# Reordering the opening of a three-layer GNN kernel: the first adjacency tile ahead of an x tile, three weight folds ahead of the first aggregation

## The chip, the cores and the metric

The kernel runs on one core of one Trainium2 chip. The metric is the device time of one execution in microseconds (us), the median over several runs. A profile is one further execution of the same program.

## What is computed

Three layers of a gated graph network with shared GRU weights run over 128 graphs of 128 nodes and 128 features. The input is normalised first and added back at the end:

```python
h = jnp.maximum(_layernorm(x, axis=-1), 0.0)
x = x + _L0_gnn_ref(h, adj, weight, w_ih, w_hh, b_ih, b_hh)
# _L0_gnn_ref:
A = (adj != 0).astype(x.dtype)
for i in range(3):
    m = jnp.einsum('bnd,de->bne', h, weight[i])
    aggr = jnp.einsum('bst,bsd->btd', A, m)
    h = _gru_cell(aggr, h, w_ih, w_hh, b_ih, b_hh)   # r, z, n gates
```

## The kernel before, in words

Four graphs make a tile of 128 x 512 (`TILE`), four tiles make a batch, and there are eight batches. One step `t` is one tile of one layer; a batch has 12 steps. The order of work is written out by hand on every engine, with semaphores between them: a head (`HEAD`) written out step by step, a loop over the middle batches (`BODY`), and a `TAIL`. In `slot(kind, b, t)` each engine does its part of step `t` and some preparation for later steps: loading x, its layer norm, casting the adjacency, and transposing.

Arithmetic is split in two float16 halves ("hi" and "lo"), so a product is three matmuls (lines 340 to 342): hi times hi, hi times lo, lo times hi. For a step, TensorE (PE) aggregates (`aggregate`, line 356, eight 128 x 128 matmuls per tile), then multiplies with the gate weights: r, z and n from the aggregate (`wgi`) and from the state (`whh`). ScalarE (ACT) copies the aggregate's hi half out of PSUM (`agg_hi`, line 510) and does the sigmoids (514, 525) and the tanh (530). VectorE (DVE) makes the lo half (`agg_lo`, 688), the product of r with the state's n part (`reset`, 737, which waits for r and which PE's last n product waits for) and the new state (`new_state`, 724 and 732). GpSimd (POOL) multiplies z with the state (920) and makes the state's lo half (901). SyncE (SP) issues nearly all transfers; the transpose of the new state for the next layer (`turn`, 271) is one of them.

The weight of each layer is multiplied once with the input gate weights (`fold(l)`, line 421, in float32). `fold(0)` needs the first part of the packed weights (`wih_loaded`); `fold(1)` and `fold(2)` need its last part, columns `W_NEXT_AT:PACKED`, 128 KB (`next_loaded`). ACT copies the folded weights out: `wgi_hi(0)` (583), `copy_folded(1)` and `(2)` (587).

The opening, in the order of each queue, is what matters here:

- SP issues x of tile 0 (two pieces), half of tile 1's x, the first weights, adjacency 0, the last weights, and adjacency 1. ACT's own queue issues the other pieces of x 0 and x 1, the `whh` weights and x of tile 2.
- PE runs 12 warm-up matmuls (`keep_warm`, 427), `fold(0)`, four more warm-up matmuls, the aggregation of step 0, `fold(1)`, `fold(2)`, and then `hidden_r(0, 0)` and `slot(HEAD, 0, 0)`.
- DVE casts adjacency 0 (`head_cast`, 675) by comparing it with zeros, in a tile of 512 zeros in PSUM: adjacency 0 and 1 use `n_ps[:, 1, :]`, later ones `fold_ps`, which is set to zero after the folded weights were read (839). Then it takes the statistics of x 2 (`head_stats(2)`, 768), makes `split_wgi`, `agg_lo(0, 0)`, `head_first_lo(1)`, `head_cast(1)`, `head_stats(3)`, `head_moments(3)` and `reset(0, 0)`, in this order.
- ACT normalises tile 1 and 2 (`head_norm`, 461) with the results of POOL (`shift`, 871), with `agg_hi(0, 0)` and both `copy_folded` between them.

The next batch's x tiles 1 and 2 are loaded by SP between the first two transposes of the new state, that of step 0 and that of step 1.

Of the kernel before, what the change touches and what calls it, by code (L numbers as in the profile page):

```python
# [5 lines left out]
P = 128  # L6
QUAD = 4
# [34 lines left out]
SECOND = {  # L42
    STATS_AT: (2, 4, 5, 7), MOMENTS_AT: (3, 5, 6, 8),
    NORM_AT[0]: (4, 6, 7, 9), NORM_AT[1]: (5, 7, 8, 10), NORM_AT[3]: (6, 8, 9, 11),
# [41 lines left out]
def gnn_program(nc, x, x_t, adj, packed, out):  # L86
# [10 lines left out]
    with ExitStack() as ctx:  # L97
# [3 lines left out]
        def psum(name, shape, dtype=f32):  # L101
            return ctx.enter_context(nc.psum_tensor(name, [P, *shape], dtype))

        def sem(name):
            return ctx.enter_context(nc.semaphore(name))
# [39 lines left out]

        fold_ps = psum("fold_ps", [TILE])

        x_loaded = [sem(f"x_loaded{j}") for j in range(TILES)]
# [28 lines left out]

        warm_made, relu_made, head_zero, head_normed, head_hi, head_lo = (
            sem("warm_made"), sem("relu_made"), sem("head_zero"), sem("head_normed"),
            sem("head_hi"), sem("head_lo"))  # L180
# [15 lines left out]
        def folded(l):  # L196
            return (fold_ps, z_ps, normed_ps[:, 0, :])[l][:, 0:GATES * P]

# [30 lines left out]
        def parts_to(j):  # L229

            return QUAD + j
# [14 lines left out]
        def _(sp):  # L246
# [58 lines left out]
            load_adj(0, 0)  # L305
            sp.dma_start(w_raw[:, W_NEXT_AT:PACKED], packed[:, W_NEXT_AT:PACKED]).then_inc(next_loaded, 16)
            load_adj(0, 1)
# [9 lines left out]
            turn_into_hT(2)  # L317
            load_x(1, 0)
            sp.wait_ge(head_lo, parts_to(3))
            turn_into_hT(3)  # L320
            for t in range(2):
                slot(HEAD, 0, t)
            load_x(1, 1)
            for t in range(2, FIRST):
                slot(HEAD, 0, t)
# [10 lines left out]
        def _(pe):  # L336
# [33 lines left out]
            def hidden_n(kind, b, t):  # L370
                l, j = layer_tile(t)
                wait(pe, h_ready, steps_to(b, t - 2))
                if kind == HEAD and t == 1:

                    pe.wait_ge(adj_ready[1], 1)
                if final(kind, t):
                    for part in range(2):
                        product(half_n(part), whh, hT[:, l, j, :, half(part)], 2)
                else:
                    product(n_ps[:, t % 2, :], whh, hT[:, l, j], 2)  # L380

            def slot(kind, b, t, late=False, first=False):

                if live(kind, t):
# [4 lines left out]
                    if first:  # L389
                        product(n_ps[:, t % 2, :], whh, hT[:, l, j], 2).then_inc(head_hidden, 1)  # L390
                        pe.wait_ge(fold_copied, 1)
                    wait(pe, z_ready, steps_to(b, t - 1))
# [37 lines left out]
            keep_warm(WARM)  # L430
            pe.wait_ge(wih_loaded, 16)
            fold(0)
            keep_warm(WARM_FOLDED)
            aggregate(HEAD, 0, 0)
            pe.wait_ge(next_loaded, 16)
            fold(1)
            fold(2)
            pe.wait_ge(wlo_ready, 1)
            hidden_r(0, 0)
# [18 lines left out]
        def _(act):  # L458
# [134 lines left out]
            act.dma_start(w_raw[:, WHH_AT:W_NEXT_AT], packed[:, WHH_AT:W_NEXT_AT]).then_inc(whh_loaded, 16)  # L593
            act.dma_start(x_nat[:, 2, :], x_dram[0, 2]).then_inc(x_loaded[2], 16)
            act.wait_ge(const_made, 3)
# [51 lines left out]
        def _(dve):  # L647
# [15 lines left out]
            def first_lo(b, j):  # L663
                dve.wait_ge(first_hi_ready, made_to(b, j))
                nc.vector.tensor_tensor(nat[:, 0, j, 1, :], normed_ps[:, j % 2, :], nat[:, 0, j, 0, :],
                                        ALU.subtract).then_inc(first_lo_ready, 1)

            def head_cast(j):

                if j < 2:  # L670
                    dve.wait_ge(head_zero, 1)
                else:
                    dve.wait_ge(zero_made, 1)
                dve.wait_ge(adj_loaded[j], 16)
                nc.vector.tensor_tensor(adj16[:, j, :, :].rearrange("p q t -> p (q t)"), adj_raw[:, j, :],  # L675
                                        n_ps[:, 1, :] if j < 2 else fold_ps[:, :], ALU.not_equal).then_inc(adj_ready[j], 1)

            def cast_adj(b, j):

                dve.wait_ge(zero_made, 1)  # L680
                dve.wait_ge(agg_made, steps_to(b - 1, TURNS + j))
                dve.wait_ge(adj_loaded[j], loads_to(b))
                nc.vector.tensor_tensor(adj16[:, j, :, :].rearrange("p q t -> p (q t)"), adj_raw[:, j, :],
                                        fold_ps[:, :], ALU.not_equal).then_inc(adj_ready[j], 1)

# [125 lines left out]
            nc.vector.memset(aggT[:, 1, 1, :], 0.0).then_inc(warm_made, 1)  # L811
            nc.vector.memset(n_ps[:, 1, :], 0.0).then_inc(head_zero, 1)
            head_stats(0)
# [5 lines left out]
            for q in (QUAD - 1, *range(QUAD - 1)):  # L819
                head_first_tile_lo(q)  # L820
            split_lo(0, whh, w_raw[:, WHH_AT:WHH_AT + GATES * P])
            head_cast(0)
            nc.vector.tensor_tensor(bias_rz[:, :], w_raw[:, BIAS_AT:BIAS_AT + 2],
# [13 lines left out]
            reset(0, 0)  # L837
            dve.wait_ge(wlo_ready, 2)
            nc.vector.memset(fold_ps[:, :], 0.0).then_inc(zero_made, 1)
            head_first_lo(2)  # L840
# [170 lines left out]
```

## Time and profile before

| | us |
|---|---|
| median of 3 runs | 432.69 |
| lowest and highest of them | 432.67, 433.83 |
| the profiled execution | 434.01 |
| its span (first to last instruction) | 432.2 |
| PE busy | 424.7 |
| POOL, ACT, DVE busy | 344.8, 342.7, 329.9 |
| share of the 16 DMA engines, SP's queue | 55.3% |

The span is the time within the profile; 1.8 us of the profiled execution lie outside it. Busy time is the time in which an engine executed; the granted clock of PE was 1.00 over the whole span. Times below are counted from the start of the span.

### The profile page before, as it was taken

How to read it: one execution, taken by the hardware profiler on the slowest of the kernel's cores; microseconds unless marked ns; L12 is line 12 of the kernel's file. 1: busy time of each engine (PE TensorE's matmuls, PEld its weight loads, DVE VectorE, ACT ScalarE, POOL GpSimd, SP SyncE). 2: the span in 40 equal slices, each digit the busy share in tenths (PEclk: the TensorE clock that was granted, in tenths of full speed). 3: DMA queues.
4: the chain of work that ended last, by engine and by line, in shares of the span. 5: the costliest groups of instructions: out<-in, count | busy, mean ns of one | idle time of the engine just before them, and what ended most of it. 6: DMA issues, size and time to landing. Idle time of an engine off the chain costs nothing.

```text
span 432.2 us, 8310 instructions
## 1 busy us (share of the span) xinstructions
PE 424.7 (98%) x2530; PEld 215.6 (50%) x2530; DVE 329.9 (76%) x707; ACT 342.7 (79%) x621; POOL 344.8 (80%) x373
## 2 busy tenths in 40 slices
PE   7999999999999999999999999999999999999995
PEld 3445555555454545454545454545454545454543
DVE  7878898778777778787878777878787778676665
ACT  6978987888788877888878887888877888776764
POOL 3898798778987799868998689886899778976465
PEclk9999999999999999999999999999999999999999
DMA  7587753784348743586435863369542874344432
GB/s 212 136 165 191 167 138 89 197 205 96 121 115 193 182 100 94 133 211 153 110 104 146 217 136 101 97 167 215 110 115 78 192 210 78 99 96 104 92 76 73
DMA packets 120981, 59.59 MB, mean 138 GB/s; under 512 B 103552, under 2 KB 104832, under 8 KB 120960
## 3 DMA queue, kind: packets, MB, share of 16 engines
q1 hardware_dynamic: 120096, 58.48, 55.3%
q10 hardware_dynamic: 864, 0.86, 0.6%
q8 instruction: 10, 0.16, 0.2%
q14 instruction: 11, 0.09, 0.1%
HBM read 25.76 MB, written 8.39 MB: 79 GB/s over the span
## 4 chain that ended last, share of the span: by engine, by line
PE 92%; DMA 2%; ACT 2%; POOL 1%; DVE 1%; issue 0%; SPq 0%; POOLq 0%; DVEq 0%; ACTq 0%
PE agg_ps L356 10%; PE r_ps L342 9%; PE r_ps L341 9%; PE r_ps L340 9%; PE n_ps L340 9%; PE n_ps L342 9%; PE n_ps L341 9%; PE z_ps L341 9%; PE z_ps L342 9%; PE z_ps L340 9%; DMA adj_raw<-in_adj 1%; DMA nat<-hT 1%; ACT normed_ps L461 1%; POOL p_buf L920 0%; ACT r_buf L514 0%
## 5 line engine op out<-in xcount | busy, mean ns | idle before, releaser
L920 POOL TENSOR_TENSOR p_buf<-z_buf,h 128x512 f32<-128x512 f32 x96 | 121.1, 1262 | 5.2 <-ACT z_buf L525 3.9
L724 DVE SCALAR_TENSOR_TENSOR n_ps<-z_buf,n_ps 128x512 f32<-128x512 f32 x95 | 66.1, 696 | 74.8 <-ACT n_ps L530 74.4
L901 POOL TENSOR_TENSOR hT<-h,hT 128x512 f16<-128x512 f32 x64 | 74.1, 1158 | 59.4 <-ACT hT L536 58.6
L530 ACT ACTIVATE n_ps<-n_ps,w_raw 128x512 f32<-128x512 f32 x95 | 62.9, 662 | 44.0 <-PE n_ps L342 44.0
L514 ACT ACTIVATE r_buf<-r_ps,bias_rz 128x512 f32<-128x512 f32 x95 | 65.3, 687 | 23.5 <-PE r_ps L342 20.5
L688 DVE TENSOR_TENSOR aggT<-agg_ps,aggT 128x512 f16<-128x512 f32 x96 | 65.8, 686 | 16.2 <-ACT aggT L510 15.9
L737 DVE SCALAR_TENSOR_TENSOR n_ps<-n_ps,bias_hn,r_buf 128x512 f32<-128x512 f32 x95 | 71.6, 753 | 1.1 <-ACT r_buf L514 0.5
L732 DVE TENSOR_TENSOR h<-p_buf,n_ps 128x512 f32<-128x512 f32 x94 | 64.5, 686 | 3.7 <-POOL p_buf L920 0.5
L525 ACT ACTIVATE z_buf<-z_ps,bias_rz 128x512 f32<-128x512 f32 x95 | 65.0, 684 | 1.6
L356 PEld LDWEIGHTS agg_ps<-adj,nat 128*128 128x128 f16 x768 | 50.8, 98 | 25.1 <-DVE adj L675 1.7
L510 ACT ACTIVATE aggT<-agg_ps 128x512 f16<-128x512 f32 x96 | 56.3, 587 | 7.5 <-PE agg_ps L356 6.9
L356 PE MATMUL agg_ps<-adj,nat 128*128 128x128 f16 x768 | 58.6, 219 | 1.9 <-DVE adj L675 1.2
L461 ACT ACTIVATE normed_ps<-x_nat,shift,rstd 128x128 f32<-128x128 f32 x124 | 55.8, 455 | 1.4 <-POOL shift L871 1.4
L909 POOL TENSOR_TENSOR x_out<-h,x_out 128x512 f32<-128x512 f32 x30 | 38.1, 1271 | 6.3 <-DVE h L732 6.3
L536 ACT ACTIVATE hT<-h 128x512 f16<-128x512 f32 x64 | 39.8, 622 | 3.7 <-DVE h L732 3.7
L875 POOL TENSOR_TENSOR h<-hT 128x512 f32<-128x512 f16 x32 | 37.1, 1158 | 0.0
L340 PE MATMUL r_ps<-hT,whh 128*128 128x512 f16 x96 | 36.4, 379 | 0.0
L341 PE MATMUL r_ps<-hT,whh 128*128 128x512 f16 x96 | 36.4, 379 | 0.0
L342 PE MATMUL r_ps<-hT,whh 128*128 128x512 f16 x96 | 36.4, 379 | 0.0
L342 PE MATMUL r_ps<-aggT,wgi 128*128 128x512 f16 x96 | 36.4, 379 | 0.0
L340 PE MATMUL r_ps<-aggT,wgi 128*128 128x512 f16 x96 | 36.4, 379 | 0.0
L341 PE MATMUL r_ps<-aggT,wgi 128*128 128x512 f16 x96 | 36.4, 379 | 0.0
(120 smaller groups left out, 815.2 us busy)
## 6 DMA issues: line engine op xcount, KB each, us to landing
adj_raw<-in_adj SPq DMA_DIRECT2D x32, 256.0 KB, 3.0
x_out<-in_x_t SPq DMA_DIRECT2D x32, 256.0 KB, 2.9
out<-x_out SPq DMA_DIRECT2D x31, 256.0 KB, 2.2
x_nat<-in_x SPq DMA_DIRECT2D x29, 256.0 KB, 3.0
nat<-hT SPq DMA_TRANSPOSE x64, 3.1
hT<-nat SPq DMA_TRANSPOSE x32, 3.1
w_raw<-in_packed SPq DMA_DIRECT2D x1, 256.0 KB, 4.1
x_nat<-in_x ACTq DMA_DIRECT2D x1, 256.0 KB, 6.0
```

What stands on the lines that cost most here:

```text
L340: nc.tensor.matmul(ps, w[:, 0, cols], h[:, 0, :], start=first, stop=False, skip_group_check=onto)
L341: nc.tensor.matmul(ps, w[:, 0, cols], h[:, 1, :], start=False, stop=False, skip_group_check=onto)
L342: return nc.tensor.matmul(ps, w[:, 1, cols], h[:, 0, :], start=False, stop=last, skip_group_check=onto)
L356: last = nc.tensor.matmul(agg_ps[:, q * P:(q + 1) * P], nat[:, l, j, part, q * P:(q + 1) * P], adj16[:, j, q, :], start=(part == 0), stop= ...
L514: nc.scalar.activation(r_buf[:, t % 2, :], r_ps[:, :], ACT.Sigmoid, bias=bias_rz[:, 0:1], scale=1 / WSCALE).then_inc(r_ready, 1)
L525: nc.scalar.activation(z_buf[:, t % 2, :], z_ps[:, :], ACT.Sigmoid, bias=bias_rz[:, 1:2], scale=1 / WSCALE).then_inc(z_ready, 1)
L688: nc.vector.tensor_tensor(aggT[:, t % 2, 1, :], agg_ps[:, :], aggT[:, t % 2, 0, :], ALU.subtract).then_inc(agg_lo_ready, 1)
L724: nc.vector.scalar_tensor_tensor(n_ps[:, p, :], z_buf[:, p, :], 1.0, n_ps[:, p, :], ALU.subtract, ALU.mult).then_inc(q_ready, 1)
L732: nc.vector.tensor_tensor(target, p_buf[:, p, :], n_ps[:, p, :], ALU.subtract).then_inc(h_ready, 1)
L737: nc.vector.scalar_tensor_tensor(n_ps[:, t % 2, :], n_ps[:, t % 2, :], bias_hn[:, :], r_buf[:, t % 2, :], ALU.add, ALU.mult).then_inc(rgh_ ...
L901: nc.gpsimd.tensor_tensor(hT[:, l + 1, j, 1, :], h32[:, l + 1, j, :], hT[:, l + 1, j, 0, :], ALU.subtract).then_inc(lo_ready, 1)
L920: made = nc.gpsimd.tensor_tensor(p_buf[:, p, cols], z_buf[:, p, cols], h32[:, l, j, cols], ALU.mult)
```

## The change

It does seven things.

1. The last weights move from the sixth place of SP's queue to the fifth of ACT's, and x 2 moves from ACT's fifth place to SP's sixth, right behind adjacency 0.
2. On PE, `fold(1)` and `fold(2)` with their wait for the last weights, and then the four warm-up matmuls, stand ahead of the first aggregation. `fold(1)` goes to `n_ps[:, 1, :]` instead of `z_ps`.
3. The zeros become the 128 columns of `fold_ps` that no fold writes, set once at the start of DVE's work; `fold(0)` waits for it. All casts of DVE compare with these, broadcast over the four graphs. The two fills of 512 columns go.
4. DVE waits for `whi_ready` 2 (ACT's copy of the first folded weights) ahead of the first cast.
5. PE's wait for `fold_copied` 1 moves from `slot(HEAD, 0, 0)` to `hidden_n` of step 1, where it takes the place of the wait for the cast of adjacency 1.
6. The next batch's x 1 is loaded right after its x 0, ahead of the transpose of tile 3, and no longer after the first state's transpose.
7. The next batch's x 2 is loaded in slot 3 instead of slot 2.

```diff
 SECOND = {
-    STATS_AT: (2, 4, 5, 7), MOMENTS_AT: (3, 5, 6, 8),
+    X_LOAD_AT: (None, None, 3, 5), STATS_AT: (2, 4, 5, 7), MOMENTS_AT: (3, 5, 6, 8),
...
         fold_ps = psum("fold_ps", [TILE])
+        zeros = fold_ps[:, GATES * P:TILE]
...
-            return (fold_ps, z_ps, normed_ps[:, 0, :])[l][:, 0:GATES * P]
+            return (fold_ps, n_ps[:, 1, :], normed_ps[:, 0, :])[l][:, 0:GATES * P]
...
             load_adj(0, 0)
-            sp.dma_start(w_raw[:, W_NEXT_AT:PACKED], packed[:, W_NEXT_AT:PACKED]).then_inc(next_loaded, 16)
+            load_x(0, 2)
             load_adj(0, 1)
...
             load_x(1, 0)
+            load_x(1, 1)
             sp.wait_ge(head_lo, parts_to(3))
             turn_into_hT(3)
-            for t in range(2):
-                slot(HEAD, 0, t)
-            load_x(1, 1)
-            for t in range(2, FIRST):
+            for t in range(FIRST):
                 slot(HEAD, 0, t)
...
                 if kind == HEAD and t == 1:
 
-                    pe.wait_ge(adj_ready[1], 1)
+                    pe.wait_ge(fold_copied, 1)
...
                         product(n_ps[:, t % 2, :], whh, hT[:, l, j], 2).then_inc(head_hidden, 1)
-                        pe.wait_ge(fold_copied, 1)
...
             pe.wait_ge(wih_loaded, 16)
+            pe.wait_ge(zero_made, 1)
             fold(0)
-            keep_warm(WARM_FOLDED)
-            aggregate(HEAD, 0, 0)
             pe.wait_ge(next_loaded, 16)
             fold(1)
             fold(2)
+            keep_warm(WARM_FOLDED)
+            aggregate(HEAD, 0, 0)
...
-            act.dma_start(x_nat[:, 2, :], x_dram[0, 2]).then_inc(x_loaded[2], 16)
+            act.dma_start(w_raw[:, W_NEXT_AT:PACKED], packed[:, W_NEXT_AT:PACKED]).then_inc(next_loaded, 16)
...
+            def not_zero(j):
+                return nc.vector.tensor_tensor(adj16[:, j, :, :], adj_raw[:, j, :].rearrange("p (q t) -> p q t", q=QUAD),
+                                               zeros.unsqueeze(1).broadcast_to([P, QUAD, P]), ALU.not_equal)
...
-            nc.vector.memset(n_ps[:, 1, :], 0.0).then_inc(head_zero, 1)
+            nc.vector.memset(zeros, 0.0).then_inc(zero_made, 1)
...
             split_lo(0, whh, w_raw[:, WHH_AT:WHH_AT + GATES * P])
+
+            dve.wait_ge(whi_ready, 2)
             head_cast(0)
...
             reset(0, 0)
-            dve.wait_ge(wlo_ready, 2)
-            nc.vector.memset(fold_ps[:, :], 0.0).then_inc(zero_made, 1)
             head_first_lo(2)
```

## Rows read from the trace of the kernel before

**Rows 1.** The page: span, then busy time by engine.
```profile
span 432.2 us, 8310 instructions
...
PE 424.7 (98%) x2530; PEld 215.6 (50%) x2530; DVE 329.9 (76%) x707; ACT 342.7 (79%) x621; POOL 344.8 (80%) x373
```

**Rows 2.** PE's busy time in eleven stretches, 27 to 420 us: their sum.
```profile
sum 393.00, PE 392.27; mean PE 35.66
```

**Rows 3.** Timeline, 0 to 14 us: start, us, engine, line, operation, [idle before].
```profile
6.26 0.91 PE L421 MATMUL fold_ps<-w_raw 128*128 128x384 f32 x2
...
7.00 1.03 PE L427 MATMUL r_ps<-aggT 128*128 128x512 f16 x4
...
7.21 0.49 ACT L583 ACTIVATE wgi<-fold_ps 128x384 f16<-128x384 f32 x1
...
8.46 0.69 DVE L675 TENSOR_TENSOR adj<-adj_raw,n_ps 128x512 f16<-128x512 int32 x1 [0.57 <-DMA adj_raw<-in_adj]
...
9.20 0.86 DVE L768 BATCH_NORM_STATS2 stats<-x_nat 128x6 f32<-128x128 f32 x4
...
9.20 0.62 PE L356 MATMUL agg_ps<-adj,nat 128*128 128x128 f16 x8 [1.17 <-DVE adj L675]
...
9.66 0.86 PE L421 MATMUL z_ps<-w_raw 128*128 128x384 f32 x2
9.89 0.57 ACT L510 ACTIVATE aggT<-agg_ps 128x512 f16<-128x512 f32 x1
...
10.83 0.68 DVE L688 TENSOR_TENSOR aggT<-agg_ps,aggT 128x512 f16<-128x512 f32 x1
...
11.01 0.38 PE L340 MATMUL r_ps<-hT,whh 128*128 128x512 f16 x1
...
11.66 0.38 PE L340 MATMUL r_ps<-aggT,wgi 128*128 128x512 f16 x1
...
12.45 0.84 ACT L461 ACTIVATE normed_ps<-x_nat,shift,rstd 128x128 f32<-128x128 f32 x2 [0.73 <-POOL shift L871]
```

**Rows 4.** Timeline, 14 to 32 us: the end of step 0's products.
```profile
14.04 0.76 DVE L737 SCALAR_TENSOR_TENSOR n_ps<-n_ps,bias_hn,r_buf 128x512 f32<-128x512 f32 x1
...
14.85 0.10 PEld L340 LDWEIGHTS n_ps<-aggT,wgi 128*128 128x128 f16 x1 [0.49 <-DVE n_ps L737]
14.85 0.48 DVE L839 MEMSET fold_ps<- 128x512 f32 x1
```

**Rows 5.** Timeline, 14 to 32 us: the first state's transpose and step 4.
```profile
23.35 1.23 SPq L271 DMA_TRANSPOSE nat<-hT  x1
...
24.63 1.94 SPq L248 DMA_DIRECT2D x_nat<-in_x  x2
...
26.68 0.38 PE L342 MATMUL z_ps<-hT,whh 128*128 128x512 f16 x1
...
27.79 0.62 PE L356 MATMUL agg_ps<-adj,nat 128*128 128x128 f16 x8 [0.73 <-DMA nat<-hT]
```

**Rows 6.** Timeline, 0 to 14 us: two transfers issued on ACT's queue.
```profile
2.15 0.45 ACTq L593 DMA_DIRECT2D w_raw<-in_packed  x1
...
2.63 0.45 ACTq L594 DMA_DIRECT2D x_nat<-in_x  x1
```

**Rows 7.** DMA issues of the whole span: KB each, median us to landing.
```profile
nat<-hT SPq DMA_TRANSPOSE x64, 3.1
...
x_nat<-in_x ACTq DMA_DIRECT2D x1, 256.0 KB, 6.0
w_raw<-in_packed ACTq DMA_DIRECT2D x1, 195.0 KB, 4.3
```

**Rows 8.** DMA issues, 14 to 24 us: the first state's transpose alone.
```profile
nat<-hT SPq DMA_TRANSPOSE x1, 4.4
```

**Rows 9.** DMA queues, 25 to 26 us: packets, MB, share of 16 engines' time.
```profile
q8 instruction: 1, 0.02, 6.1%
```

**Rows 10.** DMA in a half-microsecond stretch: us, granted clock, DMA share, GB/s.
```profile
26.00:26.50 0.50, 1.00 0.06 6
```

More of the change, by code:

```diff
@@ L175, in gnn_program @@
         lo_ready, zh_made, p_ready, result_ready = sem("lo_ready"), sem("zh_made"), sem("p_ready"), sem("result_ready")
-        warm_made, relu_made, head_zero, head_normed, head_hi, head_lo = (
-            sem("warm_made"), sem("relu_made"), sem("head_zero"), sem("head_normed"),
+        warm_made, relu_made, head_normed, head_hi, head_lo = (
+            sem("warm_made"), sem("relu_made"), sem("head_normed"),
             sem("head_hi"), sem("head_lo"))
@@ L666, in first_lo @@
                                         ALU.subtract).then_inc(first_lo_ready, 1)
+            def not_zero(j):
+                return nc.vector.tensor_tensor(adj16[:, j, :, :], adj_raw[:, j, :].rearrange("p (q t) -> p q t", q=QUAD),
+                                               zeros.unsqueeze(1).broadcast_to([P, QUAD, P]), ALU.not_equal)
             def head_cast(j):
[L670 to L673, printed above, removed]
+                dve.wait_ge(zero_made, 1)
                 dve.wait_ge(adj_loaded[j], 16)
-                nc.vector.tensor_tensor(adj16[:, j, :, :].rearrange("p q t -> p (q t)"), adj_raw[:, j, :],
-                                        n_ps[:, 1, :] if j < 2 else fold_ps[:, :], ALU.not_equal).then_inc(adj_ready[j], 1)
+                not_zero(j).then_inc(adj_ready[j], 1)
             def cast_adj(b, j):
@@ L682, in cast_adj @@
                 dve.wait_ge(adj_loaded[j], loads_to(b))
-                nc.vector.tensor_tensor(adj16[:, j, :, :].rearrange("p q t -> p (q t)"), adj_raw[:, j, :],
-                                        fold_ps[:, :], ALU.not_equal).then_inc(adj_ready[j], 1)
+                not_zero(j).then_inc(adj_ready[j], 1)
             def agg_lo(b, t):
```

## The prediction

> **What bounds the kernel now.** I began with the page and the busy time in stretches. PE is busy for 424.7 of a span of 432.2 us [rows 1], and from 27 to 420 us for 392.27 of 393 [rows 2]. No edit changes PE's work there, so time can only be won or lost in the first 28 us and by something that would stop PE later. Then I read the timeline of the opening. PE's gaps there are: between the first fold and the first aggregation, for which the cast of adjacency 0 comes last (it ends at 8.46 + 0.69 = 9.15, PE starts at 9.20) [rows 3]; a short one ahead of step 0's last n product, which waits for DVE's reset (14.04 + 0.76 = 14.80, PE at 14.85) [rows 4]; and one ahead of step 4's aggregation, which waits for the first state's transpose: the product before it starts at 26.68, so PE could go on at 26.90 and goes on at 27.79, 0.89 later [rows 5]. Last I read the transfers behind these waits [rows 6 to 10].
>
> Matmuls of 512 columns follow each other at (11.66 - 11.01) / 3 = 0.217 us [rows 3].
>
> **The queues (edit 1).** The whh weights land at 2.15 + 4.3 = 6.45, and x 2, next on ACT's queue, at 2.63 + 6.0 = 8.63 [rows 6, 7]. Adjacency 0 lands by 8.46, since the cast waits for it [rows 3]. The two queues share the engines, so what stands ahead of adjacency 0's end is now 128 KB (last weights) in place of 256 KB (x 2). In the 2.18 us between 6.45 and 8.63 at least adjacency 0 and x 2 finished, 512 KB, which makes some 235 KB per us. 128 KB less is up to 0.5 us; I take 0.4: adjacency 0 lands at about 8.05, cast 8.1 to 8.8. This gain is only worth something if PE waits for the cast.
>
> When do the last weights land, in x 2's old place? This decides the sum. Upper bound: like x 2, 8.63. Lower bound: with the share of a fair half of that rate, 128 KB of their own beside 128 KB of SP's, 1.1 us after 6.45 is 7.55; with a rate half as high again as this average, 7.2. I take 7.75, a little from 7.55 towards the upper bound, because 8.63 is a landing that was measured in this place and 7.55 rests on an average.
>
> The Trainium skill ("DMA: Bandwidth & Descriptors", section on queues, rings and completion order) says that a DMA engine takes turns between its queues packet by packet. By that rule packets of half the size would get less than half of the bytes, and the weights would land later than 7.55, which leans the same way as my choice.
>
> **PE's new order (edit 2).** Before: fold 0 at 6.26, four warm-ups from 7.00, aggregation at 9.20, two folds from 9.66 to 11.01 (1.35 us) [rows 3]. The folds hid behind step 0's first eviction: that eviction runs on ACT from 9.89 to 10.46 and on DVE from 10.83 to 11.51, and r's product from the aggregate could not start before that [rows 3]. After: the folds start at the weights' landing L, and the aggregation starts at A = L + 1.35 + 4 x 0.217 = L + 2.22. For A = 9.20 the weights would have to land at 6.98, earlier than any bound above. With L = 7.75, A = 9.97, although adjacency 0 is cast at 8.8. So the new wait is for the weights, and the four warm-ups, which lay in a gap, now lie on the path with 0.87 us.
>
> What is late next: the aggregation takes 0.62, ACT's copy starts 0.07 after it and takes 0.57, and DVE starts `agg_lo` some 0.07 later: A + 1.33 = 11.30 against 10.83 now, 0.47 later. Queued behind it on DVE are first_lo(1), cast 1, the statistics and moments of tile 3, and the reset, without a gap of note up to 14.04; the reset comes 0.47 later, at 14.51, and PE's last n product at 15.32 instead of 14.85 [rows 3, 4]. PE itself: r from the aggregate at 11.30 + 0.68 + 0.05 = 12.03 instead of 11.66, so 0.37 later, less than the DVE chain. ACT's queue has 0.73 us of idle time ahead of tile 2's norm at 12.45 [rows 3], so its copies, some 0.75 later, cost it about nothing to 0.3 us, and its later work has slack against n. All that follows hangs on PE's n and r products, so the opening costs **+0.47** (0.0 at L = 7.28, +1.35 at 8.63; at best -0.4, by which x 2's statistics could start sooner, 8.8 instead of 9.20).
>
> x 2 is now between adjacency 0 and adjacency 1 and lands about where it did, near 8.6 to 9.2; its statistics start at 9.20 now, so this costs nothing, at the worst 0.3 us, which the later `agg_lo` covers.
>
> **Zeros and waits (edits 3 to 5).** The zeros are in place before 2 us and fold 0 starts at 6.26: nothing. Of the two fills that go, the first is done before any x is there, and the second (0.48 at 14.85 [rows 4]) lies while DVE waits for ACT's next copy: nothing, or a gain within the 0.47. The cast's new wait ends with ACT's copy at 7.21 + 0.49 = 7.70 [rows 3], before adjacency 0: nothing. The trace has no cast with broadcast zeros. By element count it takes the 0.69 of now. If it took twice that, the first would be hidden (PE starts at 9.97, the cast would end at 9.5), the second would add up to 0.7 to the DVE chain, and those of the loop fall into DVE's 24% of free time [rows 1]. PE's wait for the copy of fold 1 stands ahead of step 1's n product from the state, which comes after step 0's last n product at 15.3; the copy is done before tile 2's norm starts on ACT, at 12.45 to 12.75: nothing.
>
> **The x loads (edits 6 and 7).** The first state's transpose is issued at 23.35 and lands after 4.4 us, at 27.75; the median of 64 such transposes is 3.1 [rows 5, 7, 8]. Both x loads are issued behind it, from 24.63. If they caused the 1.3 us, the change wins back the whole 0.89 us ahead of 27.79. I doubt it. They stand behind the transpose in the same queue, and from 26.0 to 26.5 the engines moved 6 GB/s at a share of 0.06 [rows 10]: nothing was loaded while the transpose was late. What did lie there is one packet of instructions, 0.02 MB, with 6.1% of the 16 engines' time in one microsecond, so 0.98 us on one engine [rows 9]. A transpose that has a share on this engine is held up by about that. The move doesn't touch it. PE's stream has as many instructions as before, so the fetch comes at the same place of the program, and both it and the transpose move by the same +0.47. Price of this edit: 0; up to -0.89 if the loads were the cause or the fetch slips out of the transpose. The moved loads have only their issue to cost: two loads together hold SP for 1.94 us [rows 5], about 1 each. Tile 1's now stands ahead of the transpose of tile 3, whose result is first wanted by step 3; tile 2's stands ahead of the transpose of step 2's state, wanted at step 6, about two steps after the 27.79 of step 4. Late by 1 us, neither stops PE. The statistics of these tiles belong to steps 4 and later.
>
> The Trainium skill ("Runtime: NRT & Kernel Launch", section on instruction fetch mechanics) says that the sequencer fetches the next 16 KiB block while it executes the current one, a cost mostly hidden. The size agrees with the packet here; by that rule the fetch follows the program's progress and stays with the transpose.
>
> **Sum.** 0 + 0.47 + 0 + 0 = +0.47 us. The profiled execution would be 434.01 + 0.47 = 434.5, its span 432.7. That execution is 1.3 above the median, so for the median: 432.69 + 0.47 = **433.15 us**. 0.3% is 1.3 us, about what a measurement of this kernel can tell from no change; this is inside it.
>
> **The rivals.**
> - *The weights are late, the transpose is freed* (22%): +0.47 - 0.89 = -0.4, 432.3. For it: the loads do stand directly behind the transpose, and the fetch might slip by a few tenths. Against: rows 9 and 10.
> - *The change does what it is for* (8%): weights by 7.2, transpose freed, -0.05 to -0.4 and -0.89: -1.0 to -1.3, 431.5. Against: the upper and middle bounds of L.
> - *Nothing moves* (12%): L near 7.3, the fetch stays: 432.6 to 432.8.
> - *Clearly slower* (8%): the weights land as x 2 did, 8.63: A = 10.85, +1.35, so 434.0. It decides from L = 8.55. A broadcast cast at double time beside L = 7.75 gives as much.
> - The forecast (50%): L from 7.5 to 8.2, fetch in the transpose: +0.2 to +0.95, 432.9 to 433.65.
>
> **How the numbers follow.** Faster by over 0.3% (below 431.39) takes most of the second rival's best half and a little of the first: 0.07. Slower by over 0.3% (above 433.99) is half or more of the last: 0.07. The rest is 0.86. The range leaves out those ends: 431.8 to 433.9.
>
> **What the profile of the changed kernel would show.** The second fold on PE at 7.5 to 8.2, and the aggregation at 9.7 to 10.4, with PE idle ahead of the folds and not ahead of the aggregation; the first cast ended before 9; `agg_lo` at about 11.3; step 0's n at about 15.3; a landing of the first state's transpose still of 4.2 to 4.4 us with a q8 packet within it, and PE's wait for it. From there a constant shift. Wrong if the weights land before 7.2 or after 8.5, if that transpose takes 3.1, or if PE gets gaps past 28 us.

## The result and the profile after

The changed kernel takes 434.57 us, the median of 22 runs, beside 433.7 us for 22 runs of the kernel before: a ratio of 1.0021 with a 95% interval of 1.0013 to 1.0029, so it is slower by 0.9 us (0.6 to 1.3). The forecast was slower by 0.47 us, at 433.15, in a range up to 433.9. The 432.69 from which the sum started was the median of three runs, and two of the three, 432.67 and 432.69, are the two fastest of the 22; that alone lowered the absolute forecast by 1.0 us, most of its miss of 1.4. The rest of the miss is in the term itself: 0.9 by these medians, 0.8 by the profiles further down, where the sum had 0.47.

The profiled execution took 434.37 us with this page (span, then busy times):

```profile
span 432.6 us, 8310 instructions
...
PE 425.3 (98%) x2530; PEld 215.9 (50%) x2530; DVE 329.4 (76%) x706; ACT 342.6 (79%) x621; POOL 344.3 (80%) x373
```

PE's eleven stretches from 27 to 420 us, summed as in [rows 2], are as full as before:

```profile
sum 393.00, PE 392.35; mean PE 35.67
```

So the loss lies in the opening, and its timeline (start, us, engine, operation, [idle before]) answers to [rows 3]:

```profile
6.43 1.17 PE L419 MATMUL fold_ps<-w_raw 128*128 128x384 f32 x2
...
7.63 0.49 ACT L582 ACTIVATE wgi<-fold_ps 128x384 f16<-128x384 f32 x1 [0.37 <-PE fold_ps L419]
...
7.90 0.91 PE L419 MATMUL n_ps<-w_raw 128*128 128x384 f32 x2 [0.30 <-DMA w_raw<-in_packed]
...
8.15 0.69 DVE L668 TENSOR_TENSOR adj<-adj_raw,fold_ps 128x512 f16<-128x512 int32 x1 [0.24 <-ACT wgi L582]
...
8.65 0.81 PE L419 MATMUL normed_ps<-w_raw 128*128 128x384 f32 x2
...
8.89 0.86 DVE L765 BATCH_NORM_STATS2 stats<-x_nat 128x6 f32<-128x128 f32 x4
...
9.29 1.03 PE L425 MATMUL r_ps<-aggT 128*128 128x512 f16 x4
...
10.16 0.61 PE L355 MATMUL agg_ps<-adj,nat 128*128 128x128 f16 x8
...
10.80 0.60 ACT L509 ACTIVATE aggT<-agg_ps 128x512 f16<-128x512 f32 x1 [0.84 <-PE agg_ps L355]
...
11.43 0.69 DVE L685 TENSOR_TENSOR aggT<-agg_ps,aggT 128x512 f16<-128x512 f32 x1 [0.82 <-ACT aggT L509]
...
12.27 0.38 PE L339 MATMUL r_ps<-aggT,wgi 128*128 128x512 f16 x1 [0.71 <-DVE aggT L685]
```

The cast of adjacency 0 is done at 8.84, but it isn't what PE waits for: the second fold starts only at 7.90, when the last weights have landed, and the folds and warm-ups then run until 10.16. Behind that ACT, DVE and PE's r product wait in a row. The timeline from 14 us answers to [rows 4, 5]:

```profile
14.43 0.73 DVE L734 SCALAR_TENSOR_TENSOR n_ps<-n_ps,bias_hn,r_buf 128x512 f32<-128x512 f32 x1
...
15.09 0.38 PE L341 MATMUL z_ps<-aggT,wgi 128*128 128x512 f16 x1
15.30 0.38 PE L339 MATMUL n_ps<-aggT,wgi 128*128 128x512 f16 x1
...
23.78 5.08 SPq L272 DMA_TRANSPOSE nat<-hT  x2
...
27.13 0.38 PE L341 MATMUL z_ps<-hT,whh 128*128 128x512 f16 x1
...
28.16 0.62 PE L355 MATMUL agg_ps<-adj,nat 128*128 128x128 f16 x8 [0.65 <-DMA nat<-hT]
```

PE's last n product (15.30) follows the z product before it (15.09) at the usual 0.21 us, so PE loses nothing there, though narrowly: DVE's reset, which n needs, ends at 15.16. In the kernel before there was a wait of 0.16 us at this place, for DVE's reset (timeline of the kernel before):

```profile
14.48 0.38 PE L342 MATMUL z_ps<-aggT,wgi 128*128 128x512 f16 x1
14.86 0.39 PE L340 MATMUL n_ps<-aggT,wgi 128*128 128x512 f16 x1
```

So r is 0.61 us later than in the kernel before (12.27 and 11.66), and n only 0.44 (15.30 and 14.86): a part of the delay is taken up by a wait that is gone.

The transpose ahead of step 4 is still waited for, with no x load behind it any more. Its landing (23.7 to 23.8 us), and the instruction queue from 25 to 26 us, answer to [rows 8, 9]:

```profile
nat<-hT SPq DMA_TRANSPOSE x1, 4.3
```

```profile
q8 instruction: 1, 0.02, 7.1%
```

### The profile page after: what moved, and what is told of

It reads as the page before. It is cut to its first block, busy times and chain, and to the rows that moved or that the text cites. A ratio compares the mean times of both kernels' runs of the same rounds, so it can differ in the third digit from the quotient of the medians.

```text
span 432.6 us, 8310 instructions
## 1 busy us (share of the span) xinstructions
PE 425.3 (98%) x2530; PEld 215.9 (50%) x2530; DVE 329.4 (76%) x706; ACT 342.6 (79%) x621; POOL 344.3 (80%) x373
## 4 chain that ended last, share of the span: by engine, by line
PE 94%; DMA 2%; ACT 1%; POOL 1%; ACTq 0%; DVE 0%; issue 0%; POOLq 0%; DVEq 0%; SPq 0%
PE agg_ps L355 10%; PE r_ps L339 9%; PE r_ps L341 9%; PE r_ps L340 9%; PE n_ps L340 9%; PE n_ps L341 9%; PE n_ps L339 9%; PE z_ps L341 9%; PE z_ps L340 9%; PE z_ps L339 9%; DMA w_raw<-in_packed 1%; DMA nat<-hT 1%; POOL p_buf L917 0%; POOL hT L898 0%; ACT aggT L509 0%
```

## The experiments

In each set the kernel before ran beside the others on the same chip. Medians are given, with the ratio to the kernel before and its 95% interval where there are enough runs. "The packet" is the first packet of the instruction queue (queue 8) after 15 us, and a "hit" is an execution in which it makes the transpose of tile 3 or that of the first state land late.

**First set** (before: 433.67). The changed kernel again, 434.36 (1.0013, 1.0001 to 1.0025):

> The changed kernel once more, for a second profile. Theory A (the wait for the last weights and the four warm-ups on the path): the second fold starts at 7.7 to 8.1, the first aggregation about 2.2 us after it, and everything behind it is 0.4 us later than in the kernel before; the time is 0.3 to 0.6 us above the kernel before. Theory B (something more than the opening, since the measured difference is 0.9 us and the profiled one 0.4): gaps of PE past 28 us, or the last weights landing at 8.3 or later in this execution.

Its second fold starts at 8.00, its aggregation at 10.26. PE has no gap after the wait for the first state's transpose, which ends at 28.43. So the opening behaves as theory A says; the time is 0.69 us above the kernel before, a little more than its 0.3 to 0.6.

PE's old order in the changed kernel, 433.75 (1.0002, 0.9993 to 1.0011):

```diff
             fold(0)
-            pe.wait_ge(next_loaded, 16)
-            fold(1)
-            fold(2)
             keep_warm(WARM_FOLDED)
             aggregate(HEAD, 0, 0)
+            pe.wait_ge(next_loaded, 16)
+            fold(1)
+            fold(2)
```

> The changed kernel with PE's old order: fold 0, four warm-ups, the first aggregation, and only then the wait for the last weights and folds 1 and 2. Theory A: the aggregation starts right after the cast, at about 8.9, step 0's last n product at 14.5 to 14.8 instead of 15.3, and the time is 0.4 to 0.9 us below the changed kernel, at or up to 0.3 below the kernel before. Theory B: it stays 0.5 us or more above the kernel before. Rival C (the folds were what bound, wherever they stand: with them behind the aggregation r's product waits for them): step 0's products start at about 11 as before, and the gain is only 0.4.

It gains 0.6 us on the changed kernel, within the 0.4 to 0.9 of theory A. PE is back to waiting for the cast (timeline):

```profile
8.54 0.62 PE L355 MATMUL agg_ps<-adj,nat 128*128 128x128 f16 x8 [1.13 <-DVE adj L668]
...
14.40 0.38 PE L339 MATMUL n_ps<-aggT,wgi 128*128 128x512 f16 x1
```

But the median isn't below the kernel before: the queues' gain doesn't show in the time. Rival C expected a gain of only 0.4 us; n comes 0.9 us earlier than in the first profile of the changed kernel (15.30), and the next run, with the folds still ahead of the aggregation, has the whole gain too.

The four warm-ups ahead of the wait for the weights, 433.71 (1.0006, 0.9997 to 1.0015):

```diff
             fold(0)
+            keep_warm(WARM_FOLDED)
             pe.wait_ge(next_loaded, 16)
             fold(1)
             fold(2)
-            keep_warm(WARM_FOLDED)
             aggregate(HEAD, 0, 0)
```

> The changed kernel with the four warm-ups between fold 0 and the wait for the last weights, so that only the folds stand ahead of the aggregation. Theory A: the aggregation starts 0.87 us earlier, at about 9.2 to 9.3, agg_lo 0.6 to 0.8 earlier, and the time falls by 0.4 to 0.7 us against the changed kernel. If the late weights alone were the cause and the warm-ups hidden, it doesn't move. The granted clock should stay at 1.00 after the aggregation.

0.65 us less than the changed kernel in the same set, as theory A has it. The timeline shows the warm-ups in the gap and the aggregation right behind the second of the later folds:

```profile
7.30 1.03 PE L425 MATMUL r_ps<-aggT 128*128 128x512 f16 x4
8.17 0.81 PE L419 MATMUL n_ps<-w_raw 128*128 128x384 f32 x2
8.81 0.81 PE L419 MATMUL normed_ps<-w_raw 128*128 128x384 f32 x2
9.46 0.61 PE L355 MATMUL agg_ps<-adj,nat 128*128 128x128 f16 x8
```

So the four warm-ups, 0.87 us of PE, are worth most of the loss: 0.65 of the 0.69 us by which the changed kernel is slower in this set.

The two x loads back in their old places, 434.59 (1.0025, 1.0013 to 1.0036):

```diff
             load_x(1, 0)
-            load_x(1, 1)
             sp.wait_ge(head_lo, parts_to(3))
             turn_into_hT(3)
-            for t in range(FIRST):
+            for t in range(2):
+                slot(HEAD, 0, t)
+            load_x(1, 1)
+            for t in range(2, FIRST):
                 slot(HEAD, 0, t)
```

(and `X_LOAD_AT` taken out of `SECOND`).

> The changed kernel with the two x loads of the next batch back in their old places, behind the first state's transpose. Theory of the prediction (a packet of instructions holds one DMA engine while the transpose moves): the transpose's landing stays at 4.2 to 4.4 us as in both kernels, and the time is that of the changed kernel within 0.2 us. Rival (the loads hold it up): the landing grows to 4.8 or more and the time rises by 0.3 us or more.

The 0.2 us against the changed kernel is within the intervals. Both theories missed here: the landing was neither 4.3 nor 4.8. The first state's transpose is issued at 23.76 with two loads right behind it, and takes the usual time; it is the one before, of tile 3, that is late. Timeline of SP's queue, then the issues from 23 to 24 us and from 20.5 to 21.5 us:

```profile
23.76 1.23 SPq L272 DMA_TRANSPOSE nat<-hT  x1
25.04 1.06 SPq L249 DMA_DIRECT2D x_nat<-in_x  x2
```

```profile
nat<-hT SPq DMA_TRANSPOSE x1, 3.1
```

```profile
hT<-nat SPq DMA_TRANSPOSE x1, 4.6
```

The packet of queue 8 lies between 23 and 24 us in this execution, in time for tile 3's transpose. So the loads by themselves don't hold this transpose up (3.1 us with both right behind it), and the packet isn't tied to one transpose.

**Second set** (before: 433.91). The kernel before itself, 433.85 (0.9995, 0.998 to 1.001):

> The kernel before, unchanged, against itself: how far two sets of its runs differ, and a second profile of its opening. Theory F (the first instruction packet of queue 8 falls at another moment in each execution, and PE loses 0.6 to 0.9 us when it falls into one of two transposes): the packet comes at another time than 25.4, and the wait at 27.8 is there only if it comes between 24.5 and 26. Theory A: the first aggregation at 9.0 to 9.3 and step 0's last n product at 14.8 to 15.0 again, 0.4 to 0.5 ahead of the changed kernel. If it is at 14.4 to 14.6 here, the first profile was one with a late opening and the change costs 0.8 to 0.9, which would account for the measured difference.

The profiled execution was the longest of its twelve, 435.52 us. Its first weights landed 2 us late, and its transpose was hit too (timeline):

```profile
8.24 0.91 PE L421 MATMUL fold_ps<-w_raw 128*128 128x384 f32 x2 [1.74 <-DMA w_raw<-in_packed]
...
10.29 0.62 PE L356 MATMUL agg_ps<-adj,nat 128*128 128x128 f16 x8 [0.28 <-DVE adj L675]
...
29.31 0.62 PE L356 MATMUL agg_ps<-adj,nat 128*128 128x128 f16 x8 [1.18 <-DMA nat<-hT]
```

One profile of an opening is a sample, and landings differ between executions by more than the change is worth.

PE's new order with the old queues, 435.32 (1.0039, 1.002 to 1.0057):

```diff
-            load_x(0, 2)
+            sp.dma_start(w_raw[:, W_NEXT_AT:PACKED], packed[:, W_NEXT_AT:PACKED]).then_inc(next_loaded, 16)
...
-            act.dma_start(w_raw[:, W_NEXT_AT:PACKED], packed[:, W_NEXT_AT:PACKED]).then_inc(next_loaded, 16)
+            act.dma_start(x_nat[:, 2, :], x_dram[0, 2]).then_inc(x_loaded[2], 16)
```

> The changed kernel with the last weights back in SP's queue behind adjacency 0 and x 2 back in ACT's. Theory A: the weights land at 8.6 to 8.9 instead of 7.9, so the folds, the aggregation (about 10.9) and all behind them come 0.7 to 0.9 us later than in the changed kernel; the time is 1.2 to 1.8 us above the kernel before. If the order on PE costs nothing by itself, it doesn't move against the changed kernel.

The second fold waits for the weights until 8.68, 0.6 to 0.8 us later than in the three profiles of the changed kernel, and the loss against the kernel before is 1.4 us in place of 0.7 to 0.9. So the time follows the weights' landing (timeline):

```profile
8.68 0.91 PE L419 MATMUL n_ps<-w_raw 128*128 128x384 f32 x2 [1.30 <-DMA w_raw<-in_packed]
...
10.94 0.61 PE L355 MATMUL agg_ps<-adj,nat 128*128 128x128 f16 x8
```

In all kernels with the folds and then the warm-ups ahead of it, the aggregation starts 2.25 or 2.26 us after the second fold (7.90 and 10.16; 8.68 and 10.94 here), against 2.22 in the prediction.

Twenty-four warm-ups of half the columns in the kernel before, 433.24 (0.9989, 0.9975 to 1.0003):

```diff
             pe.wait_ge(warm_made, 1)
-            keep_warm(WARM)
+            for _ in range(2 * WARM):
+                nc.tensor.matmul(r_ps[:, half(0)], aggT[:, 1, 1, 0:P], aggT[:, 1, 1, half(0)], start=True, stop=True)
```

> The kernel before with its first twelve warm-up matmuls made twenty-four of half the columns, which puts 24 more instructions into PE's stream. If the instruction packet belongs to PE's stream, it comes some 2 us earlier than in the same kernel without them (a step of PE has 52 instructions in 4.33 us), so it misses the first state's transpose more often and falls more often into tile 3's; if not, its time is spread as before. The time should differ from the kernel before by no more than 0.5 us, in the direction of the share of executions in which a transpose is hit.

The packet came at 19.9 in the profile; the median lies 0.67 below the kernel before, but the interval just reaches 1. Suggestive, hence the larger dose below.

PE's old order and the x loads back, 433.79 (0.999, 0.9979 to 1.0002):

> The changed kernel with PE's old order and the two x loads back behind the first state's transpose, so that only the queues, the zeros and the waits are changed. Theory of the prediction: the loads cost nothing, so it equals the kernel with only PE's old order, 433.7, within 0.2 us, and its opening is 0.3 us ahead of the kernel before. Rival: the loads cost 0.3 us or more.

It equals the kernel with only PE's old order (433.75, in the first set), so no cost of the loads shows in the time. The lead of 0.3 us that its opening was expected to have can't be told from the scatter: its aggregation came at 9.02.

**Third set** (before: 433.99). PE's old order with the twenty-four warm-ups, 433.42 (0.9988, 0.9979 to 0.9998), and the changed kernel with them, 434.18 (1.0009, 0.9994 to 1.0025):

> The changed kernel with PE's old order, and with twenty-four warm-ups of half the columns instead of twelve. Theory F (the instruction packet of PE's stream comes earlier and misses both transposes more often): 0.3 to 0.5 us below the kernel with only PE's old order, so about 433.2 to 433.4 where the kernel before has 433.8, and the packet at 19 to 22 us. If the extra warm-ups did nothing through the packet, it is at 433.7.

> The changed kernel with twenty-four warm-ups of half the columns. Theory A: the order on PE still costs it 0.7 to 1.0 us against the kernel before with the same warm-ups (433.24), so 434.0 to 434.2. Its opening: weights at 7.8 to 8.1, aggregation 2.2 us later, step 0's n product at 15.3.

The first met its numbers. The second came out at the upper end of its time, with the aggregation at 10.53 and n at 15.68, later than expected. Between the two lies PE's order alone: 0.76 us.

Two further profiles:

> The kernel before once more, for a third profile of its opening. In three executions with its queues the first aggregation came at 8.80, 9.20 and 10.29. If the first profile was late by 0.3 against the usual one, most further ones come at 8.7 to 9.0 and step 0's last n product at 14.4 to 14.6; if not, they scatter around 9.2 and 14.86.

> The changed kernel once more, for a third profile. So far its aggregation came at 10.16 and 10.26 and step 0's last n product at 15.3 and 15.4. Theory A: again 10.0 to 10.4, since its start is set by the weights' landing near 7.9. The span is 416.4 plus the start of that n product plus what the late transpose costs, within 0.2 us, in this as in every other kernel here.

The kernel before had its aggregation at 8.98 and its n product at 14.86; the aggregation is earlier than in the first profile, n isn't. The changed kernel had them at 10.38 and 15.53, somewhat later than in its first two profiles. The third profile of the kernel before also has both x loads right behind the first state's transpose, a packet at 20 to 21 us instead, and no wait. SP's queue, the landing of that transpose, and PE's timeline:

```profile
23.35 1.23 SPq L271 DMA_TRANSPOSE nat<-hT  x1
24.62 1.06 SPq L248 DMA_DIRECT2D x_nat<-in_x  x2
```

```profile
nat<-hT SPq DMA_TRANSPOSE x1, 3.1
```

```profile
26.92 0.61 PE L356 MATMUL agg_ps<-adj,nat 128*128 128x128 f16 x8
```

Compared with [rows 5], this is the same program with the same issue times, and 0.9 us of waiting is gone.

**Fourth set** (before: 433.9). What was open: whether the loss beyond 0.47 us was the opening, or more hits by the packet. Forty-eight warm-ups of a quarter of the columns put 72 instructions more into PE's stream:

```diff
             pe.wait_ge(warm_made, 1)
-            keep_warm(WARM)
+            for _ in range(4 * WARM):
+                nc.tensor.matmul(r_ps[:, 0:P], aggT[:, 1, 1, 0:P], aggT[:, 1, 1, 0:P], start=True, stop=True)
```

In the kernel before, 433.08 (0.9981, 0.9972 to 0.999):

> The kernel before with its first twelve warm-ups made forty-eight of a quarter of the columns, 72 instructions more. Theory F: the first packet of queue 8 comes at 14 to 19 us and hits neither transpose, the span is 416.4 to 416.5 above the start of step 0's last n product, and the time is 432.7 to 433.2, below the kernel before (433.8) by 0.6 to 0.9. If the packet doesn't belong to PE's stream, it is spread from 20 to 26 as before and the time is 433.8.

In the changed kernel, 434.07 (1.0001, 0.9992 to 1.001):

> The changed kernel with the same forty-eight tiny warm-ups. The opening alone costs (medians of the profiles so far) 15.41 - 14.86 = 0.55 us, so 433.3 to 433.7, 0.4 to 0.7 above its partner. If the difference stays at 0.9, it was the opening all along and the profiles of the kernel before were late ones; if it is below 0.3, the packet was most of it.

In the changed kernel with PE's old order, 433.0 (0.9982, 0.9973 to 0.9991):

> The changed kernel with PE's old order and the forty-eight tiny warm-ups. The adjacency lands earlier than in the kernel before by 0.1 to 0.4, so 0.1 to 0.4 us below the first of these three: 432.5 to 432.9, the fastest so far.

The first met its numbers. The second missed: the difference to its partner stayed at 0.99 us, the case in which it was the opening all along. The third, expected at 432.5 to 432.9, was 0.1 us above that.

And the kernel before once more:

> The kernel before, for a fourth profile of its opening and of the packet. Its step 0's last n product started at 14.86, 15.94 and 14.86, with a hit in the first two. Expected at 14.6 to 15.0; the span minus that start is 416.4 if the packet comes before 20.5, and 417.2 to 417.8 if it comes between 22 and 26.

Its n product came at 14.41, earlier than expected, and its span minus that start is 417.3, with the packet at 22.1, as expected of a hit.

The packet moved to 16.7, 17.8 and 16.7 us. In the first of the three kernels it now lies in tile 2's transpose (the issues from 15.5 to 16 us), which has room (PE goes on at 26.70 without a wait):

```profile
hT<-nat SPq DMA_TRANSPOSE x1, 3.9
```

```profile
26.70 0.61 PE L356 MATMUL agg_ps<-adj,nat 128*128 128x128 f16 x8
```

The kernel before gains 0.8 us by this alone, which beats both kernels of this study; the version with the new queues and PE's old order is no better than it. The first and second of them differ by 0.99 us (means 433.10 and 433.98, so 0.88), the second and third, which differ in PE's order alone, by 1.07. Neither tile 3's nor the first state's transpose is late in any of the three profiles: the opening alone makes the difference, and more hits aren't needed for it. In the profile of the second, 0.26 us of this is a wait of PE that the first doesn't have, since DVE waits 0.49 us for adjacency 2 ahead of the third cast. That is not the opening alone: in the third profile of the changed kernel this load was issued at the same time, 14.26, landed after 2.9 us instead of 3.2, and DVE waited 0.22.

All eighteen profiles, with PE's aggregation of step 0 and of step 3, the first packet of queue 8 after 15 us (to 0.1 us), and the landing time of tile 3's transpose and the first state's:

| kernel | step 0 | step 3 | packet | tile 3 | state | span | span - step 3 |
|---|---|---|---|---|---|---|---|
| before | 9.20 | 22.48 | 25.2 | 3.0 | 4.4 | 432.2 | 409.7 |
| before, second | 10.29 | 23.56 | 25.7 | 3.0 | 4.8 | 433.7 | 410.1 |
| before, third | 8.98 | 22.58 | 20.3 | 3.0 | 3.1 | 431.3 | 408.7 |
| before, fourth | 8.61 | 22.31 | 22.1 | 4.6 | 3.2 | 431.7 | 409.4 |
| before, 24 warm-ups | 8.80 | 22.16 | 19.9 | 3.1 | 3.1 | 431.0 | 408.8 |
| before, 48 warm-ups | 8.97 | 22.36 | 16.7 | 3.0 | 3.1 | 431.1 | 408.7 |
| changed | 10.16 | 23.01 | 25.4 | 3.1 | 4.3 | 432.6 | 409.6 |
| changed, second | 10.26 | 23.12 | 25.8 | 3.1 | 4.5 | 432.8 | 409.7 |
| changed, third | 10.38 | 23.27 | 23.1 | 4.5 | 3.1 | 432.7 | 409.4 |
| changed, 24 warm-ups | 10.53 | 23.39 | 26.1 | 3.0 | 4.4 | 433.1 | 409.7 |
| changed, 48 warm-ups | 10.38 | 23.53 | 17.8 | 3.1 | 3.0 | 432.3 | 408.8 |
| changed, x loads back | 10.12 | 23.00 | 23.0 | 4.6 | 3.1 | 432.5 | 409.5 |
| warm-ups in the gap | 9.46 | 22.28 | 22.3 | 4.6 | 3.1 | 431.9 | 409.6 |
| new order, old queues | 10.94 | 23.82 | 23.8 | 4.7 | 3.1 | 433.5 | 409.7 |
| old PE order | 8.54 | 22.11 | 20.1 | 3.1 | 3.0 | 430.9 | 408.8 |
| the same, x loads back | 9.02 | 22.30 | 24.5 | 3.1 | 4.8 | 432.4 | 410.1 |
| the same, 24 warm-ups | 9.07 | 22.36 | 20.3 | 3.1 | 3.0 | 431.2 | 408.8 |
| the same, 48 warm-ups | 8.71 | 22.36 | 16.7 | 3.1 | 3.0 | 431.1 | 408.7 |

The last column has two groups. Where neither transpose is late it is 408.7 to 408.8 (seven executions); where one is, a hit, it is 409.4 to 410.1 (eleven). The packet lies at 22.1 to 26.1 in each of the eleven, and outside this stretch in each of the seven. Everything else of a span is the column "step 3": the medians are 22.42 for the six profiles with the old queues and PE's old order, and 23.20 for the six with the new queues and the new order, a difference of 0.78 us.

## Why the prediction failed, point by point

Two numbers of the sum failed, the time it started from and the landing of the last weights, and so did two steps: the chain that it took as the later one, and the packet that was to stay with one transpose.

- **The base**: 432.69 was a median of three. Of the 22 times of the kernel before, four lie at 432.67 to 432.73 and the others at 433.52 or above. An execution of 432.7 us has a span of 430.9, and in the table every span up to 431.3 belongs to an execution without a hit. So the base was most likely the time of executions that aren't hit (this is inferred, since those two weren't profiled), while the prediction took it that each execution is. This cost 1.0 of the 1.4 us.
- **The queues (edit 1)**: the weights' landing was taken as 7.75, and the second fold started at 7.90, 8.00, 8.13 in the plain changed kernel, and at 7.86, 8.12 and 8.27 in the three others with its queues and order, so 0.3 us later (median 8.06). This is the mis-sized term of the sum. Its lower bound of 7.55 rested on 128 KB at half of 235 KB per us from 6.45 on. Neither was so: from 6.5 to 7.9 us ACT's queue (queue 10) moved only 0.04 MB, in 9.0% of the engines' time, and SP's (queue 1) 0.46 MB, in 84.8%, together some 0.36 MB per us (changed kernel, 6.5 to 7.9 us: packets, MB, share):

```profile
q1 hardware_dynamic: 252, 0.46, 84.8%
q10 hardware_dynamic: 51, 0.04, 9.0%
```

Most of the weights had moved before, beside those of `whh`, and the rest went at a share far below a half. That 7.55 came as near as it did is luck. Adjacency 0's gain was about as forecast: it landed 4.8 us after its issue instead of 5.8 in the first profiles, and 5.0 instead of 5.5 by the medians of all with the new and the old queues. The cast gained less, 8.15 instead of 8.46, since it now waits for ACT's copy, and the gain was worthless, as forecast.
- **PE's new order (edit 2)**: the new wait for the weights and the 0.87 us of warm-ups on the path were right, and they are the cause of the loss: with the old order, or with the warm-ups ahead of the wait, it is gone. The size was not right: +0.47 forecast, 0.78 by the profiles' step 3; PE's order alone is worth 0.61, 0.76 and 1.07 us by the times with twelve, 24 and 48 warm-ups.
- **DVE's chain as the later one**: wrong. The sum had r 0.37 us later and the reset, and with it n, 0.47. Measured in the first profile, r is 0.61 later, the reset 0.39 and n 0.44. The step "without a gap of note up to 14.04" overlooked 0.2 us in which DVE stood idle ahead of the reset; in the changed kernel that gap and PE's wait of 0.16 us ahead of n are gone, and n follows r without a gap of PE. In all eight profiles with the new order n starts 5.14 or 5.15 us after the aggregation, where the sum had 5.35. That n was forecast at 15.32 and found at 15.30 is luck: the aggregation was 0.19 us too late for it and the chain behind 0.21 too short. By the medians of the two groups of six profiles (at step 3 the 0.73 has grown to 0.78):

| | forecast | measured |
|---|---|---|
| aggregation, before | 9.20 | 8.98 |
| aggregation, after | 9.97 | 10.32 |
| n product, before | 14.85 | 14.74 |
| n product, after | 15.32 | 15.47 |
| n later by | 0.47 | 0.73 |

- **The one execution**: the sum compared with one profile. Its aggregation at 9.20 [rows 3] was later than in the four further profiles with its queues and order at 8.61 to 8.98, one at 10.29 aside, but at n this is worth only 0.1 us. Landings in an opening scatter by tenths of a us, and the prediction treated those of its first profile as fixed.
- **Zeros and waits (edits 3 to 5)**: the broadcast cast took 0.69 as before, and no gain of the two fills that went is seen; these edits were not tried by themselves. One detail failed: the cast's new wait was to end at 7.70 and ended at 8.12, since the first fold started 0.17 us later and took 1.17 us instead of 0.91. It is hidden behind the folds only because PE starts at 10.16. Missed altogether was that the later opening delays adjacency 2's load (issued at 14.03 instead of 13.42): the third cast waits 0.20 us for it (0.49 in one profile), though the kernel before has waits of 0.20 and 0.33 in two of its profiles too.
- **The x loads (edits 6 and 7)**: right that the loads alone aren't the cause and that an instruction packet goes with each late transpose. Wrong in the step "both it and the transpose move by the same": the packet comes at 20 to 26 us in different executions of the same program, and hits one transpose, the other, or none. The Trainium skill ("Runtime: NRT & Kernel Launch", section on instruction fetch mechanics) says that the sequencer fetches the next block while it executes the current one; that 72 instructions more ahead of it moved the packet to 16.7 to 17.8 us in three kernels agrees with that, but in a single stream its place still wandered by 5 us, which stays unexplained, and 24 instructions more (19.9, 20.3 and 26.1) can't be told from none. Not settled is whether the loads make a hit dearer: in the three profiles in which the packet met the first state's transpose with both loads behind it, this landed after 4.4, 4.8 and 4.8 us and the last column is 409.7, 410.1 and 410.1; in the three without the loads it landed after 4.3, 4.5 and 4.4 and the column is 409.6, 409.7 and 409.7.
- **The likeliest case and the range**: the direction was right; the range ended at 433.9 because it hung on a median of three runs and because of the parts above.

What stays open: whether the changed kernel is hit more often. With the twelve warm-ups or 24 of them, all seven profiles with the new order were hit and four of the eight with the old one. The last set shows that the loss is there without it, not that it adds nothing.

## What to carry to other kernels

Work that waits in a gap is free only in the gap: when instructions are moved ahead of another wait, move the fillers so that they stay ahead of the latest arrival, not behind it. Where two engines' chains meet in one instruction, look for the idle time ahead of it on either side: a delay is first taken up by it. Before an opening is reordered for one early transfer, write down the landing of every transfer that the new order waits for, and take it from several profiles, since one profile's landings may differ from the usual by as much as the edit is worth. A wait for a transfer that takes 1.3 us longer than its median is worth a look at the instruction queue in the same microsecond before anything is moved away from it.

## What the hardware showed beyond that

- One packet of 16 KB on the instruction queue (6.0 to 10.6% of 16 engines' time in one microsecond, so 1.0 to 1.7 us of one engine) makes a transpose of 128 x 1024 that is under way take 3.9 to 4.8 us instead of about 3.1. Whether this costs PE anything depends on the transpose: 0.6 to 1.4 us for tile 3's and the first state's (the last column of the table), nothing for tile 2's in the two kernels with the old order.
- With 72 instructions more ahead of it the packet comes earlier: splitting 12 warm-ups into 48 of a quarter of the columns made the kernel before 0.8 us faster (0.9981, 0.9972 to 0.999) with an opening that is otherwise the same (aggregation at 8.97).
- The issue on SP's queue takes longer beside the packet: that of two loads took 1.94, 2.57 and 2.55 us in the executions with the packet at 25.2 [rows 5], 25.7 and 24.5 us, and 1.05 to 1.07 without. In the four with the packet at 19.9 to 20.3 us, that of tile 3's transpose took 1.52 to 1.71 us instead of 1.24, and its landing stayed at 3.0 to 3.1.
- Landings at the start scatter: in four executions of the kernel before, the first 256 KB of weights were there at 6.2 to 8.2 us. A transfer of 128 KB on ACT's queue, behind 195 KB and beside 256 KB transfers on SP's, was waited for until 7.86 to 8.27 us in six executions.
